# Attention over a long context: the context turned on VectorE from 32x32 squares, probabilities rounded earlier, one subtraction moved to GpSimd

**Profiler page.** The page is one execution under the profiler, slowest core; times in us unless marked ns, Lnnn a source line. Parts: engine busy times, 40 slices in busy tenths (PEclk is TensorE's granted clock), DMA queues, the critical chain, the costliest instruction groups (busy, mean ns, idle before and its releaser), DMA issues.

```text
span 1278.8 us, 17356 instructions
## 1 busy us (share of the span) xinstructions
PE 1203.6 (94%) x5953; PEld 985.3 (77%) x5953; DVE 910.0 (71%) x1847; ACT 493.8 (39%) x1091; POOL 327.9 (26%) x312
## 2 busy tenths in 40 slices
PE   7999999999999999999999999999999999926397
PEld 6787788888888888888788888888888888825275
DVE  7853577777777777775277777777777766797584
ACT  4211244444444444442433333333333352322252
POOL 4613122222111111212122222222222231824234
PEclk9999999999999999999999999999999999968699
DMA  7311010001000100120011011000100010104692
GB/s 259 108 34 33 1 67 34 34 33 66 33 33 33 66 33 33 34 108 1 3 65 34 34 37 61 33 33 35 64 33 33 34 66 34 67 1 173 208 352 105
DMA packets 29054, 81.25 MB, mean 64 GB/s; under 512 B 4383, under 2 KB 4415, under 8 KB 24912
## 3 DMA queue, kind: packets, MB, share of 16 engines
q1 hardware_dynamic: 25648, 70.69, 15.6%
q0 software_dynamic: 3360, 9.97, 2.2%
HBM read 74.35 MB, written 8.13 MB: 65 GB/s over the span
## 4 chain that ended last, share of the span: by engine, by line
PE 85%; DVE 9%; DMA 2%; POOL 1%; ACT 1%; issue 1%; SPq 0%; POOLq 0%; DVEq 0%; ACTq 0%
PE bank L456 38%; PE bank L607 28%; PE bank L464 5%; PE bank L594 4%; PE bank L819 2%; PE bank L691 2%; PE bank L660 2%; DMA zT<-in_L_ffn_expert_w_dram 1%; DVE probs L1301 1%; DMA spectra<-mixed,gather_rows 1%; POOL rows L1797 1%; DMA stage<-in_L_xattn_hW_dram 1%; PE bank L490 1%; DVE bnst L1157 1%; DVE h L1301 0%
## 5 line engine op out<-in xcount | busy, mean ns | idle before, releaser
L938 ACT ACTIVATE probs<-bank,nbias 128x512 f32<-128x512 f32 x128 | 88.1, 688 | 448.7 <-DVE nbias L1364 448.7
L1371 DVE TENSOR_TENSOR probsT<-bank,probsT 128x512 fp32r<-128x512 f32 x128 | 88.5, 692 | 176.3 <-ACT probsT L930 176.2
L607 PE MATMUL bank<-hl_A,probsT 128*128 128x512 f32 x768 | 195.1, 403 | 1.8 <-POOL hl_A L1679 1.8
L607 PE MATMUL bank<-hl_F,probsT 128*128 128x512 f32 x768 | 195.2, 403 | 1.2 <-POOL hl_F L1679 1.2
L456 PE MATMUL bank<-hl_B,hl_D 128*128 128x512 f32 x768 | 192.3, 399 | 0.0
L456 PE MATMUL bank<-hl_C,hl_D 128*128 128x512 f32 x768 | 191.5, 398 | 0.0
L607 PEld LDWEIGHTS bank<-hl_A,probsT 128*128 128x128 f32 x768 | 139.8, 189 | 30.9 <-issue 2.0
L607 PEld LDWEIGHTS bank<-hl_F,probsT 128*128 128x128 f32 x768 | 139.8, 189 | 30.2 <-issue 1.4
L1679 POOL TENSOR_TENSOR hl_F<-stage,hl_F 128x512 fp32r<-128x512 f32 x62 | 80.0, 1291 | 321.2 <-ACT hl_F L921 321.2
L456 PEld LDWEIGHTS bank<-hl_C,hl_D 128*128 128x128 f32 x768 | 140.2, 188 | 27.5
L1679 POOL TENSOR_TENSOR hl_A<-stage,hl_A 128x512 fp32r<-128x512 f32 x62 | 80.1, 1292 | 314.2 <-ACT hl_A L921 314.2
(11 more groups left out here) (386 smaller groups left out, 1750.3 us busy)
## 6 DMA issues: line engine op xcount, KB each, us to landing
stage<-in_ctx_dram SPq DMA_DIRECT2D x32, 1024.0 KB, 4.8
stage<-in_L_ffn_expert_w_dram SPq DMA_DIRECT2D x9, 1024.0 KB, 8.1
stage<-in_L_attn_in_w_dram SPq DMA_DIRECT2D x4, 1024.0 KB, 5.9
zT<-in_L_ffn_expert_w_dram SPq DMA_DIRECT2D x3, 1024.0 KB, 7.6
rows<-in_L_ffn_expert_w_dram SPq DMA_DIRECT2D x3, 1024.0 KB, 6.2
xb<-in_x_dram SPq DMA_DIRECT2D x2, 1024.0 KB, 13.3
spectra<-in_L_attn_in_w_dram SPq DMA_DIRECT2D x2, 1024.0 KB, 5.4
mixed<-xb SPq DMA_DIRECT2D x2, 1024.0 KB, 4.6
```

Of the source, the lines that this page charges most:

```text
L607: last = nc.tensor.matmul(obank[u % 2][:], probsT[u % 2][:, a, j, :], nat[b][par][:, c, j, :], start=(j == 0 and (a, c) == PASSES[0]), sto ...
L938: nc.scalar.activation(probs[u % 2][:], sbank[u % 2][:], ACT.Exp, bias=nbias[:, q:q + 1], scale=SCALE, accum_out=rsum[:, q:q + 1]).then_in ...
L1371: nc.vector.tensor_tensor(probsT[u % 2][:, 1], tbank[u % 2][:].rearrange("p (j q) -> p j q", j=T), probsT[u % 2][:, 0].bitcast(F32), ALU.s ...
```

**Starting point.**

- time, median of 3 runs: 1282.33 us (1281.52 to 1282.8)
- profiled execution: its own time: 1280.48 us
- profiled execution: span of the trace: 1278.8 us
- TensorE matmul busy: 1203.6 us (94%)
- VectorE busy: 910.0 us (71%)
- ScalarE busy: 493.8 us (39%)
- GpSimd busy: 327.9 us (26%)
- mean granted TensorE clock: 0.977
- DMA: 81.25 MB in 29054 packets

**Reference program.**

```python
q = _lin(h, qW, qb)                       # x: 2 x 512 x 512, ctx: 2 x 8192 x 512, float32
k = _lin(c, kW, kb)                       # c = _lin(ctx, cW, cb)
v = _lin(c, vW, vb)
scores = jnp.einsum('bqf,bkf->bqk', q, k) * scale
attn = jax.nn.softmax(scores, axis=-1)
attn_out = jnp.einsum('bqk,bkf->bqf', attn, v)
x = x + _lin(attn_out + q, oW, ob)
...                                       # then a state-space part by Fourier transform, and routed experts
```

**Change tried.** TensorE's context transposes go, and the two PSUM banks they wrote (`cbank`) are no longer used for them. The context is loaded a second time, by DMA in pieces of 32 rows by 128 columns of 512 B rows, into `squares` (over `yT`, `uT` and, in the second batch, `xb`, which is put aside in DRAM and read back). VectorE transposes it there in 32x32 squares, in place. ScalarE rounds the squares into the high part, in the order 2, 1, 1, 0 blocks in the four steps of a chunk. GpSimd makes the low part, which VectorE made before. ScalarE rounds the turned probabilities ahead of the step's exponential instead of behind it. The columns of `qc` follow the order of the squares, and a partition of the context chunk now holds four rows 128 apart. The first chunk of each batch is turned by the same engines, with its subtraction on VectorE.

```diff
@@ loads (SyncE)
-        ctx_rows = ctx_in.rearrange("b (c p j) d -> (b c) p j d", p=P, j=T)
+        ctx_rows = ctx_in.rearrange("b (c j p) d -> (b c) p j d", p=P, j=T)
+        ctx_squares = ctx_in.rearrange("b (c i a) (j w) -> (b c) j a i w", c=NCH, a=SQUARE, j=T)
...
+            def load_squares(b, c):
+                for j in range(T):
+                    sp.dma_start(square_rows[b][c % 2][SQUARE * j:SQUARE * (j + 1)], ctx_squares[b * NCH + c, j]
+                                 ).then_inc(in_squares[b][c % 2], 16)
...
+            sp.wait_ge(inbias_ready, 1)
+            for c in range(2):
+                load_squares(0, c)
@@ TensorE
                     for u in range(UN):
-                        if not (last and u >= T):
-                            context_block(t, u)
                         scores(t, u)
...
+                pe.wait_ge(c0_split, T * (b + 1))
@@ ScalarE
-                def context_block(t, u):
-                    par, dd = (u // T + 1) % 2, u % T
-                    act.wait_ge(cT_ready, t * UN + (blocks + u + 1))
-                    nc.scalar.activation(ctxT[par][:, 0, dd, :], cbank[dd % 2][:], ACT.Copy).then_inc(cT_hi, 1)
+                def context_block(t, u, dd):
+                    par, blocks_before = (u // T + 1) % 2, blocks + u // T * T
+                    act.wait_ge(cT_ready, t * UN + (blocks_before + dd + 1))
+                    if dd == 0:
+                        wait_pos(act, scores_ready, base, t * UN + u)
+                    nc.scalar.activation(by_squares(ctxT[par][:, 0].rearrange("p m n -> p (m n)"))[:, dd], squares[b][par][:, dd], ACT.Copy
+                                         ).then_inc(cT_hi, 1)
...
                         if not (last and u >= T):
-                            context_block(t, u)
-                        exponentials(t, u)
+                            for dd in BLOCKS_OF_STEP[u % T]:      # ((0, 1), (2,), (3,), ())
+                                context_block(t, u, dd)
                         if not (first and u < 1):
                             turned_probs(*((t, u - 1) if u else (t - 1, UN - 1)))
+                        exponentials(t, u)
@@ VectorE
-                def context_block(t, u):
-                    par, dd = (u // T + 1) % 2, u % T
-                    dve.wait_ge(cT_hi, t * UN + (blocks + u + 1))
-                    nc.vector.tensor_tensor(ctxT[par][:, 1, dd, :], cbank[dd % 2][:], ctxT[par][:, 0, dd, :].bitcast(F32),
-                                            ALU.subtract).then_inc(cT_split, 1)
+                def next_square(t, u):
+                    par, dd = ((u + 2) // T + 1) % 2, (u + 2) % T
+                    if dd == 0:
+                        dve.wait_ge(in_squares[b][par], t * (16 * T) + 2 * (16 * T))
+                    nc.vector.transpose(squares[b][par][:, dd], squares[b][par][:, dd]).then_inc(cT_ready, 1)
...
-                        if not (last and u >= T):
-                            context_block(t, u)
                         maxima(t, u)
...
                         if not (first and u < 2):
-                            sums(*((t, u - 2) if u >= 2 else (t - 1, u - 2 + UN)))
+                            row_sums(*((t, u - 2) if u >= 2 else (t - 1, u - 2 + UN)))
+                        if not (last and u + 2 >= T):
+                            next_square(t, u)
...
+                        if not (first and u < 2):
+                            weighed_rows(*((t, u - 2) if u >= 2 else (t - 1, u - 2 + UN)))
@@ GpSimd
+                def context_block(t, u, dd):
+                    par, blocks_before = (u // T + 1) % 2, blocks + u // T * T
+                    pool.wait_ge(cT_hi, t * UN + (blocks_before + dd + 1))
+                    nc.gpsimd.tensor_tensor(by_squares(ctxT[par][:, 1].rearrange("p m n -> p (m n)"))[:, dd], squares[b][par][:, dd],
+                                            by_squares(ctxT[par][:, 0].rearrange("p m n -> p (m n)"))[:, dd].bitcast(F32), ALU.subtract
+                                            ).then_inc(cT_split, 1)
...
                             natural(t, u)
+                        if not (last and u >= T):
+                            for dd in BLOCKS_OF_STEP[u % T]:
+                                context_block(t, u, dd)
```

More of the change, by code:

```diff
@@ L35 @@
 HALF = S // 2
+SQUARE = 32
+BLOCKS_OF_STEP = ((0, 1), (2,), (3,), ())
 NBANK = 8
@@ L74 @@
              + tiles("ctx_to_v", "oWT") + ["key_row.0", "key_row.1", "x_bias", "key_bias"] + tiles("ctx_to_x", "qo0")
-             + tiles_at(0, "ctx0T") + ["ubias"] + tiles("qo1"))
+             + ["ubias"] + tiles("qo1"))
 KERNEL_JOBS = [f"{n}.{c}" for c in range(2) for n in ("Kar", "Kai", "Kcr", "Kci")]
 MID_JOBS = (tiles_at(0, "inT0", "pooledT", "inT1") + tiles("kernT") + tiles_at(0, "x_attn") + KERNEL_JOBS
-            + tiles_at(0, "normT", "u") + tiles_at(1, "ctx0T") + tiles_at(0, "z") + spectrum_jobs(0))
+            + tiles_at(0, "normT", "u", "z") + spectrum_jobs(0))
 MIX_JOBS = ["turned.0"] + [f"{n}.{g + (n == 'turned')}" for g in range(GROUPS) for n in ("turned", "mix")][:-2] + [f"mix.{GROUPS - 1}"]
@@ L88 @@
 AFTER = [JOB[f"inT0.0@{b}"] for b in range(B)]
-AHEAD = JOB["ctx0T.0@1"]
-BANK = [(n - AFTER[int(n >= AFTER[1])] + 6 + (T if AHEAD <= n < AFTER[1] else 0)) % NBANK for n in range(len(JOBS))]
+BANK = [(n - AFTER[int(n >= AFTER[1])] + 6) % NBANK for n in range(len(JOBS))]
 BEFORE = [max((m for m in range(n) if BANK[m] == BANK[n]), default=None) for n in range(len(JOBS))]
@@ L105 @@
 ROUNDED_KINDS = ("xT0", "xT1", "qWT", "x_to_q", "kWT", "q_to_ctx", "qc0", "vWT", "ctx_to_v", "oWT", "ctx_to_x",
-                 "pooledT", "inT0", "inT1", "outT", "ffnT", "normT", "ctx0T", "kernT", "turned")
+                 "pooledT", "inT0", "inT1", "outT", "ffnT", "normT", "kernT", "turned")
 ROUND = {name: k for k, name in enumerate(n for n in JOBS if kind(n) in ROUNDED_KINDS)}
@@ L235, in build @@
         bank = [ctx.enter_context(nc.psum_tensor(f"bank{n}", [P, 512], F32)) for n in range(NBANK)]
-        sbank, tbank, obank, cbank = bank[0:2], bank[2:4], bank[4:6], bank[6:8]
+        sbank, tbank, obank = bank[0:2], bank[2:4], bank[4:6]
+        square_rows = [[m.rearrange("p t n -> p (t n)").rearrange("p (i w) -> p i w", w=P) for m in pair] for pair in (
+            (yT, uT), (xb[:, 1], xb[:, 0]))]
+        squares = [[m.rearrange("p i (m c) -> p m i c", c=SQUARE) for m in pair] for pair in square_rows]
         in_x = [sem(f"in_x{b}") for b in range(B)]
@@ L272, in build @@
         cT_ready, cT_hi, cT_split = sem("cT_ready"), sem("cT_hi"), sem("cT_split")
+        c0_ready, c0_hi, c0_split = sem("c0_ready"), sem("c0_hi"), sem("c0_split")
+        in_squares = [[sem(f"in_squares{b}{n}") for n in range(2)] for b in range(B)]
+        x_put, x_back = ([sem(f"{n}{b}") for b in range(B)] for n in ("x_put", "x_back"))
         nat_hi, nat_split = sem("nat_hi"), sem("nat_split")
         pv_ready, sums_updated = sem("pv_ready"), sem("sums_updated")
+        x_kept = nc.dram_tensor("x_kept", [B, P, T * D], F32)
         mixed = nc.dram_tensor("mixed", [TOKENS, 2 * D], F32)
@@ L280, in build, with in_squares_order, by_squares @@
         block = ctx.enter_context(nc.Block())
+        def in_squares_order(w):
+            return w.rearrange("p (j m c) -> p m j c", j=T, c=SQUARE)
+        def by_squares(w):
+            return w.rearrange("p (m i c) -> p m i c", m=T, c=SQUARE)
         def matrix(w):
@@ L344, in attention_loads, with put_x @@
                 base, blocks = b * STEPS, b * BLOCKS
-                sp.wait_ge(filled, JOB[f"ctx0T.3@{b}"] + 1)
                 for c in range(2, NCH):
                     if c > 2:
-                        sp.wait_ge(cT_ready, blocks + T * (c - 2))
+                        sp.wait_ge(cT_split, blocks + T * (c - 2))
+                        load_squares(b, c)
                     sp.wait_ge(nat_split, base + T * (c - 1))
                     load(f"chunk{c}@{b}", ctx_rows[b * NCH + c])
+                    if b == 0 and c == 3:
+                        put_x(1)
+                    if b == 0 and c == 5:
+                        sp.wait_ge(x_put[1], 16)
+                        load_squares(1, 0)
                 for c in range(2):
-                    sp.wait_ge(cT_ready, blocks + BLOCKS - T + T * c)
+                    if b == 1:
+                        sp.wait_ge(cT_split, blocks + BLOCKS - T + T * c)
+                        sp.dma_start(xb[:, 1 - c].rearrange("p t n -> p (t n)"), x_kept[1 - c]).then_inc(x_back[1 - c], 16)
                     sp.wait_ge(nat_split, base + STEPS - T + T * c)
                     load(f"in{c}@{b}", matrix(in_w[c * D:(c + 1) * D]))
+            def load_squares(b, c):
+                for j in range(T):
+                    sp.dma_start(square_rows[b][c % 2][SQUARE * j:SQUARE * (j + 1)], ctx_squares[b * NCH + c, j]
+                                 ).then_inc(in_squares[b][c % 2], 16)
+            def put_x(b):
+                if b == 1:
```

(101 more changed lines are left out.)

**Outcome.** New time over old: 0.956, so faster.

| | before | after |
|---|---|---|
| time, median | 1282.57 us | 1226.41 us |
| ratio, 95% interval | | 0.956 (0.9541 to 0.9579) |
| profiled execution: its own time, span | 1280.48, 1278.8 us | 1225.57, 1223.7 us |
| TensorE matmul busy | 1203.6 us (94%) | 1148.9 us (94%) |
| VectorE busy | 910.0 us (71%) | 793.5 us (65%) |

The median of after is of four executions: three lie between 1225.57 and 1226.61 us, and one of 2969.3 us, for which nothing here shows a cause, stays out of the ratio. The kernel became 56 us faster.

The account below looks back on a forecast made before the run. The prediction took TensorE to set the pace where the change acts: 1282 us, less 56 us for the removed context transposes, plus 12 us for GpSimd holding VectorE, gave 1238 us, between 1223 and 1264.

Parts of the forecast that it names:

- TensorE alone fills a step of 6.44 us: In the attention steps: removing four context transposes saves 0.44 us in each of 120 steps, 53 us, plus 3.5 us in first chunks.
- VectorE can follow: In an attention step VectorE, busy about 5.0 us, swaps a 678 ns subtraction for an equally long transpose; about 1 us left over.
- GpSimd's new subtractions hold VectorE: In the attention steps: half the new subtractions hold VectorE for their length, 0.65 us a step, costing 0.1 us a step, 12 us.
- The first chunk's new chain stays mostly behind the products: In the first chunk: the new loads, transposes and subtractions stay mostly hidden behind the products there; no separate cost given.
- The strongest way to a slower time: In the attention steps: each new subtraction holds VectorE 1.29 us, transpose takes twice 678 ns; 1346 us; slower by over 0.2%: 0.12.

**Why the prediction was right, and which of its terms was not.**

The main cause of the 56 us is that TensorE's four context transposes a step are gone, which took its step from 6.44 to 5.98 us, and that VectorE's round, its work in a step together with its wait for ScalarE's answer, was made short enough for TensorE to run on without a wait. With the transposes put back into the changed kernel it took 1276.42 us instead of 1226.41, so 50 of the 56 us hang on them. With only the order of ScalarE changed in the kernel before it took 1281.08 against 1282.4 us. With the transposes gone and the new subtractions on GpSimd, but ScalarE's old order, it took 1358.13 us, more than before. The transposes taken away by themselves were not run.

- **TensorE alone fills a step of 6.44 us, of which 0.44 us are context transposes; 53 us in 120 steps and 3.5 us for the first chunks.** Right in its mechanism. The step became 5.98 us, and the two attentions 24.6 and 26.1 us shorter from the first weighing to the last. That the sum comes out at 56 is in part luck: 50.7 us in the attentions instead of 53, in part because the first two steps of each wait for other engines (with the transposes put back the first weighing started at 156.08 us, without them at 156.10); 5.9 us ahead of the two attentions instead of 3.5, a difference that no run explains; and 1.5 us lost behind them.
- **VectorE can follow: 5.0 us busy, the subtraction of 678 ns against a transpose of the same length, and a shorter wait.** Right, and too careful. The transpose took 704 ns, and VectorE was left with 2.00 us idle in a step, not 1. The second microsecond is the addition that VectorE makes for the state-space kernel's running term, 743 ns instead of 1799, which the prediction had not counted. It gave the earlier rounding half a sentence, yet with ScalarE's old order the whole gain was lost (1358.13 us). That order brings back two things, the wait of 1.42 us and GpSimd beside the addition; by the sums either alone stays under TensorE's step (3.98 + 1.42 = 5.40 us for the wait, which was not run alone), and both together, 7.23 us, do not. VectorE's old round, 5.02 us of work and 1.42 us of waiting for the exponential and rounding that it had itself set off, was as long as TensorE's step. That it would have stayed at 6.44 us had the transposes alone left the kernel before is read from that trace, and was not tried by itself.
- **GpSimd's new subtractions hold VectorE, 0.65 us a step on average, which costs 0.1 us a step, 12 us in all.** This term failed; in the steps it measured nothing, and it is all of the distance between the forecast of 1238 us and 1226 us. Held time, by which a GpSimd subtraction lengthens the VectorE instruction beside it, was taken as a share of GpSimd's busy time, but it depends on which instruction stands beside it. ScalarE's new order moved GpSimd's subtractions behind the running term's addition and beside VectorE's transpose and its update of the weighed rows, which took 0.70 and 0.73 us there. And even where GpSimd holds VectorE, time is lost only beyond TensorE's step: with the context rows rounded ahead of the exponential the addition was held again, 1641 ns, and the kernel took 1222.49 us, the same within its interval.
- **The first chunk's new chain stays mostly behind the products.** Right. The chain of waits of the changed kernel runs through it (start us, us, what):

```profile
131.44 7.33 DMA spectra<-in_ctx_dram
...
138.79 2.49 DVE spectra L1181 x4
141.28 2.38 DVE hl_B L1187 x4
```

  but TensorE is busy for 19.99 us of the 20 from 130 to 150, and the first weighing comes 3.3 us earlier than before. What is not hidden comes behind it. In the profiled execution, from 150 to 156 us, TensorE is busy for 3.80 of 6 us and waits for GpSimd's subtractions, and the first weighing then takes 4.54 us, at a mean granted clock of 0.72 from 156 to 162 us, against 3.04 us in the kernel before. These 1.5 us are what the first attention gained less than the second.
- **The strongest way to a slower time, every subtraction holding VectorE for its length and a transpose of twice the length, 1346 us.** The transpose was not long, but the other half exists: with ScalarE's old order GpSimd held two of VectorE's instructions in three steps of four, the round was 7.2 us, and the kernel took 1358.13 us. That this is near 1346 is chance, since a wait of 1.42 us a step, which the prediction's sum did not hold, stood in the place of the long transpose.

The Trainium skill, page "SBUF — State Buffer", section "Who interferes with whom", says that a VectorE instruction with two inputs in SBUF contends with a GpSimd instruction that reads SBUF, and that one with at most one such input, outside the two-port modes, does not. Its section "SBUF: two separate sides" says that whoever starts first keeps the other out for its whole length. The traces agree: the addition (term and sum in SBUF) took 743 ns alone and 1785 behind a subtraction, while the transpose, with one input, and the weighed rows, with the second in PSUM, took 0.70 and 0.73 us beside one.

**What to carry to other kernels.**

Add up an engine's round with the waits for answers that it set off itself, beside the bottleneck's step: an engine busy for 71% can have a round as long as that step, and work taken off the bottleneck can then be worth nothing until the round is cut too (here read from the trace, not run). Ask of work moved to GpSimd which VectorE instructions it will stand beside, not how many microseconds it has. An order of issue that changed nothing in the kernel before (0.9986) was worth 132 us in the changed one, where TensorE's step is shorter and GpSimd has twice the subtractions.

**What the runs showed of the hardware.**

With ScalarE's old order in the changed kernel, a VectorE instruction on one column was held as long as a full one: it took 1.24 us instead of 0.21, 1.03 us more, when it started behind a GpSimd subtraction that ended 1.22 us later, and the addition on 512 columns took 1.06 us more. GpSimd is held in the same way: its subtraction took 1.74 us instead of 1.29 when it started while VectorE's addition was running. The two took turns, two of each in 3 us (304.28 to 307.29).

The second load of the context, 38 MB more and almost four times the packets, cost nothing that shows in the steps: the loads of 256 KB in rows of 512 B landed 5.2 us after their issue in the median, and no wait there is put down to them. Only VectorE's first transpose waited for one, 5.0 us, while TensorE was busy with other products.
